# Overlapping the normalisation of the next weight tile with the codebook picks of this one, with four mask buffers and values in PSUM

### What is the reference?

```python
# x (128, 64, 1024), weight (1024, 1024), lora_B (1024, 64), lora_A (64, 1024), codebook (128,), all float32
lora_delta = lora_B @ lora_A * (32.0 / 64)
cb = codebook / jnp.clip(jnp.max(jnp.abs(codebook)), 1e-08)
scale = jnp.exp(scale_log)                       # one for each row and group of 128 columns
wg = (weight + lora_delta).reshape(O, I // 128, 128)
normalized = wg / scale
thresholds = (cb[:-1] + cb[1:]) * 0.5
idx = jnp.searchsorted(thresholds, normalized, side='left')
quantized = cb[idx]
w = (quantized - normalized) + normalized
w_eff = (w * scale).reshape(O, I) + lora_delta
out = x + x @ w_eff.T
```

### What does the change do?

VectorE adds the delta to the next tile and normalises it between the fourth and the fifth pick of this one, for which w_raw gets three buffers. Masks get four buffers instead of two. Seven of the nine picks are written out, and take their value from a bank of PSUM (`lists`), where the inverse scale now lies too; the loop keeps the other two. The first value is put into w_q by a DMA instead of by ScalarE. The units of TensorE have three accumulators instead of four, and their copies by ScalarE, the transposes of weight tiles and the deltas stand at other places in the order. Groups 0, 1 and 2 of x are transposed within tile 0 and group 3 in tile 2, with buffers of their own. At the start lora_B is loaded first, by SyncE's queue and with rows that lie together, the scale's exponential is finished on VectorE instead of GpSimd, and the first delta is multiplied ahead of the lists. Lines that the change removes stand in the kernel above and are mostly left out of the diff.

```diff
...
+    FIXED = 7
...
-    lb = lora_b.rearrange("(t p) r -> p t r", p=P)
+    lb = lora_b.rearrange("(p t) r -> p t r", p=P)
...
-        mask = at("mask", [P, 2, I], 148, BF16)
...
+        w_raw = at("w_raw", [P, 3, I], 128)
+        w_q = at("w_q", [P, 2, I], 140)
+        w_eff = at("w_eff", [P, C, Q, 32], 148)
+        mask = at("mask", [P, 4, I], 152, BF16)
+        delta = [at(f"delta{i}", [P, I], kb) for i, kb in enumerate((160, 164, 196))]
+        a_sb = at("a_sb", [RANK, I], 168)
+        b_t = at("b_t", [RANK, O], 172)
+        x_even = at("x_even", [P, GR // 32, KQ], 120)
...
+        x_t1 = at("x_t1", [P, C, GR], 112)
...
+        lists, s_inv = acc[:, 3, 0:2 * NCB], acc[:, 3, 2 * NCB:2 * NCB + OT * GROUPS]
...
-            return acc[:, u % 4, 0:OB]
+            return acc[:, u % 3, 0:OB]
...
             def load_w(t):
+                if t >= 3:
+                    sp.wait_ge(q_back, t - 2)
+                sp.dma_start(w_raw[:, t % 3], wt[t]).then_inc(w_in[t % 3], 16)
+            def start_q(t):
                 if t >= 2:
...
+                    sp.wait_ge(q_whole, t - 1)
+                dst = w_q[:, t % 2].rearrange("p (g n) -> p g n", g=GROUPS)
+                sp.dma_start(dst, first_value[:].unsqueeze(1).broadcast_to([P, GROUPS, P])).then_inc(wq_set[t % 2], 16)
...
+            sp.dma_start(b_sb, lb).then_inc(b_in, 16)
             load_w(0)
...
             load_w(1)
...
+            load_early(0)
+            load_early(1)
+            sp.wait_ge(first_set, 1)
+            start_q(0)
+            start_q(1)
             load_w(2)
...
+            sp.wait_ge(xt_ready, 1)
+            load_early(2)
             load_w(3)
...
+            start_q(2)
+            sp.wait_ge(xt_ready, 2)
+            load_early(3)
             load_w(4)
...
-            store_units(12, UNITS - 4)
+            start_q(3)
+            load_w(5)
+            start_q(4)
+            load_w(6)
+            start_q(5)
+            store_units(0, 4)
+            load_w(7)
+            start_q(6)
+            store_units(4, 7)
+            start_q(7)
+            store_units(7, 16)
+            sp.wait_ge(delta_made, OT)
+            next_x(RES)
+            next_x(RES + 1)
+            store_units(16, UNITS - 4)
...
+            def finish(t):
+                if t == 0:
+                    pool.wait_ge(scale_ready, 1)
+                q, n = w_q[:, t % 2], w_raw[:, t % 3]
+                wg, sc = scaled(t)
+                pool.wait_ge(picked, t + 1)
+                pool.tensor_tensor(q, q, n, ALU.subtract).then_inc(q_less, 1)
+                pool.wait_ge(q_less, t + 1)
+                pool.tensor_tensor(q, q, n, ALU.add).then_inc(q_back, 1)
+                pool.wait_ge(q_back, t + 1)
+                pool.tensor_tensor(wg, wg, sc, ALU.mult).then_inc(q_scaled, 1)
+                pool.wait_ge(q_scaled, t + 1)
+                pool.wait_ge(delta_copied, t + 1)
+                if t:
+                    pool.wait_ge(w_turned, t)
+                pool.tensor_tensor(*whole(t), ALU.add).then_inc(q_whole, 1)
+                pool.wait_ge(q_whole, t + 1)
+                dg, one = diagonal(t)
+                pool.tensor_tensor(dg, dg, one, ALU.add).then_inc(weff_made, 1)
             split_resident(0)
+            split_resident(1)
             for t in range(OT - 1):
...
+                finish(t)
+                if t in (0, 2):
+                    split_resident(2 + t // 2)
...
+            def prepare_x(g):
+                dve.wait_ge(x_in[g % 2], 64 * (g // 2 + 1))
+                if g >= 2:
+                    dve.wait_ge(xhi_ready, g if g > 2 else 1)
+                    dve.wait_ge(xlo_ready, g if g > 2 else 1)
+                raw = x_even[:] if g < RES and g % 2 == 0 else x_raw[:, g % 2]
+                src = raw.rearrange("p b (c i) -> p b c i", i=32)
+                dst = turned_x(g).rearrange("p c (b j) -> p b c j", j=32)
...
+            dve.tensor_copy(pieces[:].rearrange("p a n -> p (a n)"), lists).then_inc(pieces_ready, 1)
+            def add_delta(t):
+                n = w_raw[:, t % 3]
+                dve.wait_ge(w_in[t % 3], 16 * (t // 3 + 1))
+                dve.wait_ge(delta_made, t + 1)
+                dve.tensor_tensor(n, n, p_delta[:], ALU.add).then_inc(delta_added, 1)
+            def normalize(t):
+                ng = w_raw[:, t % 3].rearrange("p (g n) -> p g n", g=GROUPS)
+                si = s_inv[:, t * GROUPS:(t + 1) * GROUPS].unsqueeze(2).broadcast_to([P, GROUPS, GSIZE])
+                dve.wait_ge(delta_added, t + 1)
+                dve.tensor_tensor(ng, ng, si, ALU.mult).then_inc(normalized, 1)
+            dve.wait_ge(pieces_ready, 1)
+            dve.tensor_copy(first_value[:], pieces[:, 1, 0:1].broadcast_to([P, P])).then_inc(first_set, 1)
+            dve.wait_ge(powers_made, 2)
+            then(dve.tensor_scalar(s_e[:], s_log[:], 1.0 / 5040, None, ALU.mult))
+            for f in (720, 120, 24, 6, 2, 1):
+                then(dve.scalar_tensor_tensor(s_e[:], s_e[:], 1.0 / f, s_log[:], ALU.add, ALU.mult))
+            then(dve.scalar_tensor_tensor(s_e[:], s_e[:], 1.0, s_p1[:].bitcast(F32), ALU.add, ALU.mult))
+            dve.tensor_tensor(scale[:], s_e[:], s_p2[:].bitcast(F32), ALU.mult).then_inc(scale_ready, 1)
+            add_delta(0)
             dve.wait_ge(scale_ready, 1)
...
+            dve.reciprocal(s_inv, scale[:]).then_inc(rest_done, 1)
+            dve.wait_ge(rest_done, 1)
+            normalize(0)
+            pairs = dve.value_load(trips[0:1, 0:1], min_val=1, max_val=(NCB - 1 - FIXED) // 2)
...
+            def pick(t, first, last):
+                q = w_q[:, t % 2]
+                for k in range(first, last + 1):
+                    if k == 1:
+                        dve.wait_ge(wq_set[t % 2], 16 * (t // 2 + 1))
+                    else:
+                        dve.wait_ge(piece_done, FIXED * t + k - 1)
+                    dve.wait_ge(mask_made, FIXED * t + k)
+                    dve.copy_predicated(q, mask[:, (t + k - 1) % 4].bitcast(U16),
+                                        lists[:, NCB + k:NCB + k + 1].broadcast_to([P, I])).then_inc(piece_done, 1)
+            def pick_rest(t):
+                q = w_q[:, t % 2]
+                dve.wait_ge(piece_done, FIXED * (t + 1))
+                with dve.Fori(0, pairs) as i:
+                    for k in range(2):
+                        dve.wait_ge(rest_made, rest_masks(pairs, t, i * 4 + (2 * k + 2)))
+                        dve.nop(nofuse=True)
+                        dve.wait_ge(rest_done, rest(pairs, t, i * 2 + k))
+                        dve.nop(nofuse=True)
+                        dve.copy_predicated(q, mask[:, (t + FIXED + k) % 4].bitcast(U16),
+                                            value[:, k:k + 1].broadcast_to([P, I])).then_inc(rest_done, 1)
+            for t in range(OT):
+                pick(t, 1, 2 if t == 0 else 3)
                 if t >= 2:
                     lo_of_w(t - 2)
...
+                if t == 0:
+                    prepare_x(0)
+                pick(t, 3 if t == 0 else 4, 4)
+                if t < OT - 1:
+                    add_delta(t + 1)
+                    normalize(t + 1)
+                if t == 0:
+                    prepare_x(1)
+                pick(t, 5, FIXED)
+                if t in (0, 2):
+                    prepare_x(2 + t // 2)
+                pick_rest(t)
+                dve.wait_ge(rest_done, rest(pairs, t + 1, 0))
                 dve.nop(nofuse=True).then_inc(picked, 1)
...
+            dg, one = diagonal(OT - 1)
+            q, n = w_q[:, (OT - 1) % 2], w_raw[:, (OT - 1) % 3]
+            wg, sc = scaled(OT - 1)
+            dve.wait_ge(picked, OT)
+            dve.tensor_tensor(q, q, n, ALU.subtract).then_inc(last_step, 1)
+            dve.wait_ge(last_step, 1)
+            dve.tensor_tensor(q, q, n, ALU.add).then_inc(last_step, 1)
+            dve.wait_ge(last_step, 2)
+            dve.tensor_tensor(wg, wg, sc, ALU.mult).then_inc(last_step, 1)
             lo_of_w(OT - 2)
+            dve.wait_ge(last_step, 3)
+            dve.wait_ge(delta_copied, OT)
+            dve.wait_ge(w_turned, OT - 1)
+            dve.tensor_tensor(*whole(OT - 1), ALU.add).then_inc(last_step, 1)
+            dve.wait_ge(last_step, 4)
+            dve.tensor_tensor(dg, dg, one, ALU.add).then_inc(last_made, 1)
             lo_of_w(OT - 1)
...
                 act.wait_ge(delta_added, t + 1)
...
+                if t >= 3:
+                    act.wait_ge(q_whole, t - 2)
+                act.copy(delta[t % 3][:], p_delta[:]).then_inc(delta_copied, 1)
...
+            def masks(t, first, last):
+                n = w_raw[:, t % 3]
+                for k in range(first, last + 1):
+                    if k == 1:
+                        act.wait_ge(normalized, t + 1)
+                    if k > 4 or t and k < 3:
+                        act.wait_ge(piece_done, FIXED * t + k - 4 if k > 4 else FIXED * t - 2 + k)
+                    elif t and k == 3:
```

(166 more changed lines are left out.)

95 lines of the change are left out of this document (3 added, 92 removed).

### Where does the old version spend its time?

The page is one execution under the profiler, slowest core; times in us unless marked ns, Lnnn a source line. Parts: engine busy times, 40 slices in busy tenths (PEclk is TensorE's granted clock), DMA queues, the critical chain, the costliest instruction groups (busy, mean ns, idle before and its releaser), DMA issues.

```text
span 801.9 us, 10129 instructions
## 1 busy us (share of the span) xinstructions
PE 683.8 (85%) x3250; PEld 570.5 (71%) x3250; DVE 509.4 (64%) x496; ACT 274.6 (34%) x397; POOL 274.5 (34%) x184
## 2 busy tenths in 40 slices
PE   1311285785897999999999999999999999999998
PEld 0100174675897888888888888888888888888886
DVE  4889889999988634555555555555555555555542
ACT  0665656677514223222222222222222222222220
POOL 5275586655272022222223333322222222222220
PEclk9999998796898999999999999999999999999999
DMA  9202330111013313433344434433333343344311
GB/s 188 53 15 63 79 80 29 51 54 54 27 40 92 80 52 79 117 119 105 121 119 111 119 109 121 108 107 105 105 105 105 105 105 105 105 117 119 105 76 54
DMA packets 50962, 72.18 MB, mean 90 GB/s; under 512 B 5696, under 2 KB 42688, under 8 KB 50944
## 3 DMA queue, kind: packets, MB, share of 16 engines
q1 hardware_dynamic: 48640, 71.32, 32.2%
q10 hardware_dynamic: 2304, 0.62, 0.5%
HBM read 38.37 MB, written 33.55 MB: 90 GB/s over the span
## 4 chain that ended last, share of the span: by engine, by line
PE 69%; DVE 20%; ACT 4%; issue 3%; DMA 2%; DVEq 1%; ACTq 0%
DVE w_q L512 11%; PE p_delta L861 9%; PE p_delta L859 9%; PE p_delta L860 9%; PE acc L820 7%; PE acc L861 6%; PE p_turn L861 6%; PE acc L860 6%; PE p_turn L859 6%; PE acc L859 6%; PE p_turn L860 6%; ACT mask L688 3%; DMA y_out<-in_L_cond_lora_B_dram 2%; DVE w_raw L493 2%; DVE t_f L532 2%
## 5 line engine op out<-in xcount | busy, mean ns | idle before, releaser
L377 POOL TENSOR_TENSOR op_f_s<-op_f_a,op_f_b 128x512 f32<-128x512 f32 x26 | 33.5, 1289 | 382.8 <-DVE op_f_b L569 382.8
L820 PE MATMUL acc<-w_hi,x_hi 128*128 128x256 f32 (+1 forms) x320 | 100.8, 332 | 34.7 <-DVE w_lo L481 23.1
L512 DVE COPY_PREDICATED w_q<-mask,value 128x1024 f32<-128x1024 uint16 x64 | 113.4, 1772 | 15.7 <-ACT value L687 6.6
L726 ACT CAST op_hi_a<-op_f_a 128x1024 fp32r<-128x1024 f32 x26 | 27.4, 1054 | 272.9 <-DVE op_f_a L569 272.9
L820 PEld LDWEIGHTS acc<-w_hi,x_hi 128*128 128x128 f32 x320 | 67.5, 211 | 43.2 <-DVE w_lo L481 25.1
L820 PE MATMUL acc<-w_lo,x_hi 128*128 128x256 f32 (+1 forms) x320 | 98.2, 323 | 0.0
L820 PE MATMUL acc<-w_hi,x_lo 128*128 128x256 f32 (+1 forms) x320 | 98.0, 323 | 0.0
L859 PE MATMUL p_delta<-w_hi,op_hi_a 128*128 128x512 f32 x208 | 80.9, 389 | 0.0
L860 PE MATMUL p_delta<-w_lo,op_hi_a 128*128 128x512 f32 x208 | 80.9, 389 | 0.0
L861 PE MATMUL p_delta<-w_hi,op_lo_a 128*128 128x512 f32 x208 | 80.9, 389 | 0.0
L574 DVE TENSOR_TENSOR op_lo_a<-op_f_a,op_hi_a 128x1024 fp32r<-128x1024 f32 x26 | 31.9, 1226 | 66.2 <-POOL op_f_s L383 66.2
(11 more groups left out here) (136 smaller groups left out, 1631.9 us busy)
## 6 DMA issues: line engine op xcount, KB each, us to landing
x_raw<-in_x_dram SPq DMA_DIRECT2D x128, 256.0 KB, 5.6
out_dram<-y_out SPq DMA_DIRECT2D x56, 512.0 KB, 2.7
w_raw<-in_L_cond_weight_dram SPq DMA_DIRECT2D x8, 512.0 KB, 3.6
out_dram<-y_out SPq DMA_DIRECT2D x32, 128.0 KB, 2.0
y_out<-in_L_cond_lora_B_dram ACTq DMA_DIRECT2D x1, 256.0 KB, 14.2
a_sb<-in_L_cond_lora_A_dram ACTq DMA_DIRECT2D x1, 256.0 KB, 15.2
y_out<-in_condB_codebook_dram ACTq DMA_DIRECT2D x1, 64.0 KB, 5.3
s_log<-in_L_cond_scale_log_dram ACTq DMA_DIRECT2D x1, 32.0 KB, 7.8
```

Of the source, the lines that this page charges most:

```text
L377: pool.tensor_tensor(s3, a11, s1, ALU.subtract).then_inc(s_made, 1)
L512: dve.copy_predicated(q, mask[:, k].bitcast(U16), value[:, k:k + 1].broadcast_to([P, I])).then_inc(piece_done, 1)
L726: act.copy(op_hi[k, i][:], op_f[k, i][:]).then_inc(op_hi_ready, 1)
L820: ins = pe.matmul(dst, xs, ws, start=first, stop=last)
```

### How long did it take before?

| what | before |
|---|---|
| time, median of three runs | 802.8 us |
| the profiled execution's own time | 803.68 us |
| its span | 801.9 us |
| TensorE matmuls busy | 683.8 us (85%) |
| VectorE busy | 509.4 us (64%) |
| ScalarE busy | 274.6 us (34%) |
| GpSimd busy | 274.5 us (34%) |

### What was predicted before the run?

The prediction took VectorE to bound the kernel until about 224 us, then TensorE. Shorter tiles and an earlier start, limited by TensorE, move the last block from 224 to 190 us, about 34 us gained: 768 us, range 755 to 782.

### What happened to the run time?

The kernel now needs 5.6% less time.

The changed kernel takes 758.3 us (median of four runs, 757.7 to 759.04), against 802.9 us before. The ratio is 0.9444, with a 95% interval of 0.9428 to 0.9461: 44.6 us faster. The forecast was 768 us, between 755 and 782 us.

A forecast was written before the change was run, and what follows sets the result against it.

The forecast's parts named there:

- Picks of 1.31 us plus 0.1 us between them: VectorE's picks: with values and inverse scale in PSUM, each takes about 1.31 us plus a 0.1 us gap, nine taking 12.7 us.
- A tile of 17 us, with its masks ready: Weight preparation on VectorE: picks, add, multiply and split make 17 us a tile, with the next tile's masks ready at its start.
- A start 8 us earlier: Start of the kernel: the 14.21 us lora_B load and slowed multiply before the first pick at 31.66 us shrink by 8 us.
- TensorE as a second limit, the last block of eight units at 190 us instead of 224: After the tiles: TensorE wants about 17.5 us a tile, some six units remain, and the last block starts at 190 us.
- the price of a unit: TensorE's matmuls: one unit takes 3.75 us, from 48 matmuls in 7.51 us.
- VectorE's work behind the last split, hidden under the last block: After the last split: VectorE's 30.17 busy us there are hidden under TensorE's last block.
- The other side, 815 us by new waits: Strongest contrary case: ScalarE and VectorE wait for units and transposes, a tile takes 25 us, about 815 us; slower given 0.03.

### Why was the prediction right, and the term that was too large?

**The main cause is an operand's place.** In the kernel before, each pick (copy_predicated) read mask and value from SBUF and in three middle tiles the looped picks took 1758 ns on average: about 3 us beside GpSimd's passes and 1.3 to 1.4 us behind them. In the changed kernel seven of nine picks read the value from PSUM and take 1322 ns on average and 1366 ns at most, whether GpSimd works or not. With that one operand put back in SBUF the changed kernel took 806.06 us instead of 758.32: the 47.7 us are more than the whole gain of 44.6 us. There these picks took 2312 ns on average, each of three read in a row ended about 1.2 us after a pass of GpSimd had ended, and the passes of GpSimd grew from 2.4 to 3.3 us: the two engines took turns. The kernel before with its values in PSUM (its picks written out, and three accumulators for TensorE's units instead of four) took 784.9 instead of 802.65 us.

**Picks of 1.31 us plus 0.1 us between them.** Right in size and cause, although the forecast took the 1758 ns for the time of a pick beside GpSimd, while it is a mean over picks with and without it. In the kernel before the split with one operand in PSUM took 1210 ns beside GpSimd, and the multiply with two operands in SBUF 2121 ns. After the change the written-out picks take 1322 ns, and the multiply, whose inverse scale lies in PSUM too, 1220. Where only the values were moved in the kernel before, the multiply still took 2429 ns and GpSimd's pass beside it 3243. What the inverse scale's place is worth in time by itself was not tried.

**A tile of 17 us, with its masks ready.** Right: from the first pick of the second tile at 46.30 us to the end of the last pick at 166.5 us it is 17.2 us a tile, the single ones between 16.3 and 18.4, against about 22.3 for a middle tile before. VectorE waited only 4.1 us in all for the masks of the written-out picks. It needs the buffers and the order as well. With two mask buffers instead of four the changed kernel took 773.0 us, and with the next tile's normalisation behind the picks 773.2. In both VectorE waited 14 to 15 us longer for masks and values.

**A start 8 us earlier.** Right: the first pick begins at 23.0 instead of 31.66 us. The load at the head of its chain took 9.21 instead of 14.21 us (it is now that of lora_A), and the multiply ahead of it 1.23 instead of 4.70 us. With lora_B loaded in the old way it began at 32.3 us, and the kernel took 766.0 us, so the start is on the path.

**TensorE as a second limit, the last block of eight units at 190 us instead of 224.** The limit is there: the last tile's weights were ready at 173.0 us, but TensorE came to their transposition only at 177.35 us. Block 0 started at 86.1 us, where 87 was forecast. What missed is the size of the gain at the last block. The forecast put 34 us there (802.8 less 34 is about 768), and it is 44.7 us. Its two numbers do not belong to the same event. In the kernel before the last split began at 224.0 us, but TensorE began the last block only at 228.7, when it had ended the unit ahead of it (ScalarE's copy of that unit starts at 228.73). In the changed kernel the split began at 179.3 us and the block at 184.0. So 4.7 us are a misread starting point. The other 6 us lie between the last tile and the last block. The last tile ended at 166.5 us instead of 168, and about five and a half units and two transpositions behind it took 17.4 us. The forecast had six units of 24 matmuls at 3.75 us, 22.5 us. That price came from 48 matmuls in 7.51 us of the kernel before, and that stretch did not run at the full clock. Busy time by stretch, first of the kernel before:

```profile
214.50:222.10 7.60, 7.55 (x50) 7.55 (x51) 6.75 (x7) 0.82 (x3) 0.00 (x0) 0.78 0.22 71
```

Then of the changed kernel:

```profile
86.10:96.70 10.60, 10.59 (x74) 10.59 (x75) 9.79 (x8) 6.77 (x10) 9.00 (x4) 1.00 0.33 100
145.70:154.20 8.50, 8.50 (x50) 8.50 (x51) 6.81 (x6) 8.19 (x12) 4.05 (x2) 0.66 0.19 63
168.70:177.40 8.70, 8.70 (x75) 8.70 (x74) 4.21 (x5) 1.78 (x4) 0.00 (x0) 1.00 0.24 75
```

The third number from the end is the granted clock, and 1.00 is 2.4 GHz. From 168.7 us on 72 matmuls took 8.63 us at 1.00, so a unit takes 2.9 us. At 0.78, where part of the stretch was granted only 1.2 GHz, a unit took 3.75 us, and at 0.66, right after TensorE had waited 5.2 us for an accumulator, 4.3 us. The first row is the exception: from 86.1 us on, right after a wait of 4.4 us, 72 matmuls took 10.62 us, 3.5 us a unit, although its granted clock reads 1.00. Until 90 us the matmuls followed each other there at 213 ns, as they do from 146 to 151 us at a granted clock of 0.50, and then at 120 ns. Why the row does not show it stays open. The slow pace came after waits, and from 161.7 us to the last block there was neither: nearly five and a half units at 2.9 instead of 3.75 us are 4.7 of the 6 us. The step that failed is thus the price of a unit, together with the start of the last block before.

**VectorE's work behind the last split, hidden under the last block.** Wrong, but without effect on the sum. The chain of work that ended last runs through it: the last split ends at 180.5 us, VectorE's quadrant sums and the transpose of x fill the time to 207.3 us, and the copies of the last units stand behind them in ScalarE's order, so TensorE got its last unit at 209.5 us. It was as long before: from the last split to the end of the four plain row tiles 77.8 us, now 77.2.

**The other side, 815 us by new waits.** It did not come, but without the parts that go with it the new order is slower than the old: the changed kernel with its values in SBUF, the next tile's normalisation behind the picks, two mask buffers and the old load of lora_B took 819.8 us, 17 us more than the kernel before. How these 17 us divide between longer picks, the order, the three accumulators and the DMA that fills w_q was not separated. The PSUM bank that the values took from the accumulators has a price too: in the kernel before with values in PSUM and three accumulators TensorE waited 28.1 us for unit copies instead of 7.0.

### What carries over to other kernels?

Where an operation of VectorE and one of GpSimd run side by side and both are longer than alone, look at where VectorE's operands lie: one small operand moved to PSUM freed both engines here, and moved back it cost the changed kernel 47.7 us. Then see what the faster engine waits for next; without the two extra mask buffers, or without the early normalisation, about a third of the gain was gone again. Take TensorE's price of a piece of work from a stretch in which it waits as much, and is granted as much clock, as it will after the change, since the same 24 matmuls took 4.3 us at 0.66 behind a wait and 2.9 us in a steady stretch at 1.00. And take both ends of a forecast gain from the same event in the two kernels.

### What was not expected of the hardware?

- In the rows read, VectorE and GpSimd did not share a rate; a pick waited for the running pass to end, whole, and then took 1.2 us. The order that starts the picks together with the passes paid more: all nine picks of a tile took 2090 ns on average in the changed kernel with values in SBUF, against 1778 ns in the kernel before, where the multiply and the split ran beside the first passes.
- The cost falls on both sides. GpSimd's pass over the diagonal, 128x128, took 1361 ns before and 460 ns after, although its own operands lie in SBUF in both.
- The value is one column, read with a broadcast. Even this one number for each partition, read from SBUF beside the mask, was enough to make a 128x1024 pick wait.
